# A reordered way in, way out and routing in an attention and expert kernel

## The chip, the cores and the metric

The kernel runs on one core of one Trainium2 chip. The metric is the device time of one execution in microseconds (us); lower is better.

## What is computed

The reference is a transformer block on x of 4 x 1024 tokens by 256, in float32: a modulated attention-like layer, then a mixture of 8 experts with 2 choices a token. Cut to what matters:

```
mod = (silu(c) @ wmod) -> sa, ca, ga, sb, cb, gb            # six rows of 256 for each batch
ga, gb = kept at least 0.25 away from zero
h = layernorm(x) * (1 + ca) + sa
q, v, gate = h @ Wq.T, h @ Wv.T, silu(h @ Wg.T)
y = q * scan(lam, v);  y = layernorm(y) * gamma + beta
x = x + ga * ((y * gate) @ Wo.T)
h = layernorm(x) * (1 + cb) + sb
logits = h @ Wg + bg;  top 2 of 8, with a softmax over the two
pos = place of each choice in its expert's buffer; those beyond capacity 1229 are dropped
out = x + gb * sum over choices of gate * (gelu(rows @ W1 + b1) @ W2 + b2)
```

## The kernel before

Tokens are worked in 16 groups of 256 (GROUPS, two tiles of 128). The order on every engine is written out by hand, with semaphores. Every product in float32 is made of three products of a high and a low half (lines 337 to 339), so every operand is split: ScalarE copies the high half (names in hi), VectorE subtracts to get the low half (lo).

**Way in.** SyncE's queue (q1) loads groups 0 and 1 of X, the four attention matrices in one transfer (wraw, 8 KB to a partition), small rows, then X's groups 2 to 7; ScalarE's queue (q10) loads wm in two parts. TensorE makes the modulation's columns from the first part (line 878), turns the normed x (line 894), makes the gate's row (L886) and begins the values of group 0. Behind them lie h_rows (L706), h_hi, h_lo (L1327).

**Steps 0 to 15.** In step s TensorE makes values and queries of group s, turns the normed y of s-1, the normed x of s+1, makes the logits of s-4, turns y of s, makes the gates of s, turns h2 of s-3, and makes the outputs of s-1. VectorE runs scans (states, L1296), y_product, gated, y_stats, z_lo, means, h_lo, residual (L1335) and the statistics of x and h; GpSimd runs the second layernorm's three passes (h2_normed, h2_scaled, h2_shifted: L545, L555, L565), then rstds (L529 to L538, which turn variances into scales by a power), and at the steps in WO_STEP scaled_wo (L506), one step on scaled_wo_lo (L512), in front of rstds. Step 1 holds the three other modulation rows (other_mod_rows, L1213). The first expert's W1 and W2 are split in steps 7 to 14 and after them (first_w1_hi, first_w1_lo, first_w2_hi, first_w2_lo).

**Way out.** The last group's y is normed by GpSimd and ScalarE (y_normed, L683), multiplied and split whole, and put through outputs_of; the last two groups' second layernorm is finished on VectorE (last_centred L1354, last_shifted L1365), TensorE turns them and makes logits. In its waits TensorE runs products nobody reads (spin_attention, spin).

**Routing.** select finds the best and second expert for two parts of the tiles: the first TA = 24 tiles, then 8. Then counts, places and one-hot matrices (L1463 to L1502), from which TensorE makes tables of token numbers; token_numbers (L1507 to L1513) of the first expert let GpSimd gather its rows (s_first counts the first two tiles), and the remaining one-hots (others) precede TensorE's first product of an expert.

```
for n in range(1, J // JC):
    others(n)
```

**Experts.** For each of 8 experts three chunks of tiles: rows turned, up (W1), gelu, down (W2), scatter with addition; the next expert's weights are loaded by load_weights, W2 first, as soon as the raw buffers are free.

## Time and profile before

| | us |
|---|---|
| median of 3 runs (613.38 to 615.53) | 615.24 |
| the profiled execution | 613.9 |
| its span | 612.1 |
| PE busy (share of the span) | 566.5 (93%) |
| DVE busy | 458.3 (75%) |
| POOL busy | 340.3 (56%) |
| ACT busy | 270.0 (44%) |

PE is TensorE's matmuls, DVE VectorE, ACT ScalarE, POOL GpSimd. The profile is of one execution on the chip. Busy shares are means over stages with different limits, so each stage has to be read by itself.

### The profile page before, as it was taken

What the parts mean: (1) busy time and instruction counts of PE and PEld (TensorE: products, weight loads), DVE (VectorE), ACT (ScalarE), POOL (GpSimd) and SP (SyncE); (2) the same over time, 40 slices, a digit from 0 to 9 for tenths busy, and PEclk for the clock granted to TensorE, in tenths of its full rate; (3) what the DMA queues carried; (4) which work ended last, traced back from release to release, by engine and by line L of the source; (5) the groups of instructions that cost most, each with busy time, mean ns of one, the idle gap of its engine ahead of it and who ended that gap; (6) DMA issues with size and microseconds to landing.
All of it is one profiled execution on the core that took longest, in us unless ns stands there. A gap on an engine that the chain in (4) does not pass through costs nothing.

```text
span 612.1 us, 11801 instructions
## 1 busy us (share of the span) xinstructions
PE 566.5 (93%) x4156; PEld 535.7 (88%) x4157; DVE 458.3 (75%) x1083; ACT 270.0 (44%) x485; POOL 340.3 (56%) x360
## 2 busy tenths in 40 slices
PE   3878999999885899999999999999999999999993
PEld 2767989999764799899999989989989989998993
DVE  1788889998889687786777688876679765786643
ACT  3646688767423554252334262444234423244200
POOL 5249787877743716545545657455565653442333
PEclk9999999999996999999999999999999999999998
DMA  7447362352272726634734755664484652332222
GB/s 244 138 113 246 116 234 87 104 167 77 96 232 28 200 69 135 153 61 80 206 87 78 187 135 90 161 148 79 95 227 78 156 137 47 73 75 27 27 28 35
DMA packets 54322, 72.76 MB, mean 119 GB/s; under 512 B 9064, under 2 KB 45804, under 8 KB 54000
## 3 DMA queue, kind: packets, MB, share of 16 engines
q0 software_dynamic: 17488, 31.16, 26.1%
q1 hardware_dynamic: 35936, 39.16, 20.2%
q10 hardware_dynamic: 832, 1.58, 0.8%
q8 instruction: 40, 0.66, 0.4%
q14 instruction: 26, 0.21, 0.1%
HBM read 47.84 MB, written 24.04 MB: 117 GB/s over the span
## 4 chain that ended last, share of the span: by engine, by line
PE 61%; DVE 9%; issue 1%; ACT 1%; DVEq 0%; ACTq 0%
PE psum L337 19%; PE psum L339 19%; PE psum L338 19%; PE psum L1070 3%; DVE glo L1607 2%; DVE W1lo L1590 1%; DVE ghi L1605 1%; DVE ohlo L1491 1%; PE psum L950 1%; DVE ohcp L1502 1%; DVE yu L1575 1%; DVE oheq L1499 1%; ACT hThi L819 0%; PE psum L894 0%; PE psum L972 0%
## 5 line engine op out<-in xcount | busy, mean ns | idle before, releaser
L631 POOL DMA_INDIRECT out<-yb,sidx x77 | 122.3, 1588 | 174.3 <-DVE yb L1579 144.1
L828 ACT ACTIVATE g<-psum,b1c 128x512 f32<-128x512 f32 (+2 forms) x168 | 101.9, 612 | 125.8 <-PE psum L339 121.6
L337 PE MATMUL psum<-W2hi,ghi 128*128 128x256 f32 (+1 forms) x536 | 151.8, 283 | 0.7 <-DVE yu L1575 0.7
L339 PE MATMUL psum<-W2hi,glo 128*128 128x256 f32 (+1 forms) x536 | 151.5, 283 | 0.0
L338 PE MATMUL psum<-W2lo,ghi 128*128 128x256 f32 (+1 forms) x536 | 151.2, 282 | 0.0
L337 PE MATMUL psum<-hThi,W1hi 128*128 128x384 f32 (+3 forms) x344 | 120.2, 349 | 1.8 <-DVE hTlo L1546 1.5
L338 PE MATMUL psum<-hTlo,W1hi 128*128 128x384 f32 (+3 forms) x344 | 117.7, 342 | 0.0
L339 PE MATMUL psum<-hThi,W1lo 128*128 128x384 f32 (+3 forms) x344 | 117.7, 342 | 0.0
L616 POOL DMA_INDIRECT xg<-token_rows,gidx x80 | 90.8, 1135 | 33.6 <-issue 33.0
L1607 DVE TENSOR_TENSOR glo<-g,ghi 128x512 fp32r<-128x512 f32 (+2 forms) x168 | 100.8, 600 | 5.8
L337 PEld LDWEIGHTS psum<-W2hi,ghi 128*128 128x128 f32 (+1 forms) x536 | 101.1, 189 | 1.5 <-DVE yu L1575 1.3
L338 PEld LDWEIGHTS psum<-W2lo,ghi 128*128 128x128 f32 (+1 forms) x536 | 101.2, 189 | 0.2
L339 PEld LDWEIGHTS psum<-W2hi,glo 128*128 128x128 f32 (+1 forms) x536 | 101.0, 188 | 0.0
L1575 DVE TENSOR_TENSOR yu<-psum,b2r 128x256 f32<-128x256 f32 x80 | 33.7, 422 | 70.4 <-PE psum L339 63.9
L1605 DVE CAST ghi<-g 128x512 fp32r<-128x512 f32 (+2 forms) x168 | 66.0, 393 | 26.3 <-ACT g L828 24.9
L337 PEld LDWEIGHTS psum<-hThi,W1hi 128*128 128x128 f32 x344 | 64.9, 189 | 6.5 <-issue 2.1
L339 PEld LDWEIGHTS psum<-hThi,W1lo 128*128 128x128 f32 x344 | 64.8, 188 | 4.8
L338 PEld LDWEIGHTS psum<-hTlo,W1hi 128*128 128x128 f32 x344 | 64.9, 189 | 4.2
L819 ACT ACTIVATE hThi<-psum 128x384 fp32r<-128x384 f32 (+2 forms) x46 | 20.8, 507 | 81.9 <-PE psum L1070 58.5
L337 PE MATMUL psum<-hhi,whi 128*128 128x256 f32 x192 | 55.1, 287 | 1.6 <-DVE hlo L1327 0.9
L339 PE MATMUL psum<-hhi,wlo 128*128 128x256 f32 x192 | 53.5, 279 | 0.0
L338 PE MATMUL psum<-hlo,whi 128*128 128x256 f32 x192 | 53.5, 279 | 0.0
(182 smaller groups left out, 971.8 us busy)
## 6 DMA issues: line engine op xcount, KB each, us to landing
W1raw<-w SPq DMA_DIRECT2D x8, 1024.0 KB, 5.4
W2raw<-w SPq DMA_DIRECT2D x8, 1024.0 KB, 5.8
X<-x SPq DMA_DIRECT2D x16, 256.0 KB, 3.4
out<-x SPq DMA_DIRECT2D x16, 256.0 KB, 2.2
token_rows<-GB SPq DMA_DIRECT2D x16, 256.0 KB, 3.0
token_rows<-h SPq DMA_DIRECT2D x16, 256.0 KB, 2.4
out<-zeros SPq DMA_DIRECT2D x1, 1280.0 KB, 5.8
xg<-token_rows,gidx POOLq DMA_INDIRECT x80, 3.8
```

The costliest lines, as they stand in the source:

```text
L337: eng.matmul(dst, lh, rh, start=(i == 0), stop=False)
L338: eng.matmul(dst, lh, rl, start=False, stop=False)
L339: mm = eng.matmul(dst, ll, rh, start=False, stop=(i == n - 1))
L616: pool.indirect_dma_start(out=xg[o][:, t, :], out_offset=None, in_=rows_dram, in_offset=bass.IndirectOffsetOnAxis(ap=gidx[:, e, t:t + 1].b ...
L631: pool.indirect_dma_start(out=out, out_offset=bass.IndirectOffsetOnAxis(ap=sidx[:, e, t:t + 1].bitcast(U32), axis=0), in_=yb[:, t, :], in_ ...
L819: act.activation(hThi[:, k, at(o, c)], psum[:, 6 + k, 0:n], ACT.Copy).then_inc(s_thi, 1)
L828: act.activation(g32[m % NG][:, 0:n], psum[:, m % 4, 0:n], ACT.Gelu_apprx_tanh, bias=b1c[:, e, m:m + 1]).then_inc(s_gelu, 1)
L950: mm = pe.matmul(logits_at(g)[:, t * E:(t + 1) * E], h2T[g % 2][:, k, t * P:(t + 1) * P], rw[:, k, :], start=(k == 0), stop=(k == KD - 1))
L1070: tr = pe.transpose(psum[:, 6 + k, i * P:(i + 1) * P], xg[o][:, t0 + i, k * P:(k + 1) * P], ident[:])
L1575: v.tensor_tensor(u[0:M, :], psum[0:M, 4 + (TILES_BEFORE[c] + i) % 2, 0:D], b2r[0:M, e, :], ALU.add).then_inc(s_yu, 1)
L1605: v.tensor_copy(ghi[:, m, at(o, c)], g32[m % NG][:, 0:n]).then_inc(s_ghi, 1)
L1607: v.tensor_tensor(glo[:, m, at(o, c)], g32[m % NG][:, 0:n], f32(ghi[:, m, at(o, c)]), ALU.subtract)\
```

## The change

It reorders three stretches and leaves the arithmetic of the block as it is.

- **Loads.** The attention matrices come as four transfers of 2 KB a partition, between the loads of X (values' matrix, queries', gates', output's), and wm in three parts. VectorE takes the low halves of the first two before the modulation's columns, and the statistics of group 2 ahead of step 0.
- **Modulation rows.** Two rows are made ahead of step 0 (one product of 512 columns), one in step 0, one in step 1; ScalarE copies two of them.
- **GpSimd in the steps.** From step 2 on rstds stands ahead of scaled_wo_lo, and WO_STEP has 3 for 2.
- **Way out.** The last y is normed on VectorE, after one power on GpSimd; the last group is multiplied, split and put through its outputs by halves into another bank, right behind the outputs of group 14; both last residuals and their statistics stand ahead of last_centred.
- **Routing.** The parts are 18 and 14 tiles; pieces of select stand in steps 12 to 14. The first expert's W1 and W2 are split here: high halves on ScalarE before the first one-hots, W1's low half on VectorE between token_numbers and others, W2's low half in place of tables, which follow. The second expert's weights are loaded once the first two tiles are gathered. The products that nobody reads are 8 and 16 of 128 columns, where they were 6 and 12 of 512.

```diff
-    TA = TILES - 4 * TG
+    TA = TILES - 7 * TG
...
-WO_STEP = [0, 1, 2, 5]
+WO_STEP = [0, 1, 3, 5]
...
+    def load_attn_w(w):
+        sp.dma_start(wraw[:, w], attn_wT[:, w]).then_inc(s_attnw[w], 16)
+    load_x(0, 0)
+    load_attn_w(1)
+    load_x(1, 1)
+    load_attn_w(0)
+    load_x(2, 0)
+    load_attn_w(2)
     for dst, src in ((gcol, ln_gamma), (bcol, ln_beta), (rw, router_w), (rb, router_b.partition_broadcast(P)),
                      (b1c, b1)):
...
+    load_attn_w(3)
+    for g in range(3, XFIRST):
...
+    sp.wait_ge(s_modr2, 2)
...
+    sp.wait_ge(s_first, 16 * FIRST)
+    load_w1(1)
+    load_w2(1)
     for e in range(2, E):
-        load_weights(e)
+        load_w2(e)
+        load_w1(e)
...
+    def last_root(n, kind, g):
+        k = KIND[kind]
+        pool.wait_ge(s_ve, n)
+        if kind == "y":
+            pool.wait_ge(s_yn, TG * (g - 1))
+        pool.tensor_tensor(rs[g % 2][:, k], ve[g % 2][:, k], neghalf[:, k], ALU.pow).then_inc(s_root, 1)
...
+        if s == 1:
+            scaled_wo_lo(0)
+        if s == GROUPS - 1:
+            last_root(1, "y", s)
+        rstds(s)
+        if s > 1 and s - 1 in WO_STEP:
             scaled_wo_lo(WO_STEP.index(s - 1))
-        rstds(s)
         if s in WO_STEP:
             scaled_wo(WO_STEP.index(s))
...
+    last_root(2, "h", GROUPS - 2)
+    last_root(3, "h", GROUPS - 1)
...
+    act.dma_start(wm[:, :, 2 * D:4 * D], wmod_k[:, :, 2 * D:4 * D]).then_inc(s_modga_in, 16)
+    act.dma_start(wm[:, :, 4 * D:], wmod_k[:, :, 4 * D:]).then_inc(s_modrest_in, 16)
...
+        for k in range(KD):
+            act.wait_ge(s_lz, k + 1)
+            act.activation(zghi[g % 2][:, k, :], zg[g % 2][:, k, :], ACT.Copy).then_inc(s_lzhi, 1)
...
+    attn_w_hi(1)
     x_normed(0)
-    act.wait_ge(s_attnw, 16)
-    for w in (1, 0, 2):
-        act.activation(whi[:, w], wraw[:, w], ACT.Copy).then_inc(s_whi, 1)
+    attn_w_hi(0)
+    attn_w_hi(2)
...
-        if 7 <= s < 9:
-            first_w1_hi(s - 7)
-        if 9 <= s < 11:
-            first_w2_hi(s - 9)
...
+        if s == 0:
+            act.wait_ge(s_modrow, 1)
+            act.activation(modr[:, 1, :], psum[0:B, BO, D:2 * D], ACT.Identity).then_inc(s_modr2, 1)
+        if s == 1:
+            act.wait_ge(s_modps, 2)
+            act.activation(modr[:, 2, :], psum[0:B, BH, 0:D], ACT.Identity, bias=1.0).then_inc(s_modr2, 1)
...
+    for i in range(KD):
+        first_w1_hi(i)
+    for i in range(2):
+        first_w2_hi(i)
...
-            if c == 0 and not last:
+            if c == (1 if first else 0) and not last:
...
-    mod_rows(BO, 2, 1).then_inc(s_modps, 1)
+    pe.wait_ge(s_modga_in, 16)
+    mod_rows(BO, 2, 2).then_inc(s_modps, 1)
...
+        if s == 0:
+            pe.wait_ge(s_modrest_in, 16)
+            mod_rows(BH, 4, 1)
         if s == 1:
-            pe.wait_ge(s_modrow, 1)
-            mod_rows(BO, 3, 1)
-            mod_rows(BH, 4, 2).then_inc(s_modps, 1)
+            mod_rows(BH, 5, 1, D).then_inc(s_modps, 1)
...
-    spin_attention(8, BX)
+    spin_attention(7, BX)
     turn_yn(GROUPS - 1)
+    spin_attention(1, BX)
     outputs_of(GROUPS - 2)
+    last_outputs()
     logits(GROUPS - 4)
-    pe.wait_ge(s_gate, GROUPS)
-    spin_attention(2)
-    outputs_of(GROUPS - 1)
...
-            pe.matmul(psum[:, BG, :], W1hi[:, 0, 0:P], W1hi[:, 0, 0:512], start=True, stop=True)
-    pe.wait_ge(s_w1hi, 1)
-    spin(6)
+            pe.matmul(psum[:, BY, 0:P], ident[:], ident[:], start=True, stop=True)
+    spin(8)
...
-    spin(12)
+    spin(16)
...
+    def variance(kind, g):
+        v.wait_ge(s_mv[kind], TG * (g + 1))
+        k = KIND[kind]
+        v.tensor_scalar(ve[g % 2][:, k], mv[g % 2][:, k, :, 1], EPS, None, ALU.add).then_inc(s_ve, 1)
...
+        v.wait_ge(s_root, 1)
+        v.wait_ge(s_ynT, g - 1)
+        for t in range(TG):
+            v.tensor_scalar(yn[q][:, t, :], bank(BY)[:, t, :], mv[q][:, k, t, 0:1], rs[q][:, k, t:t + 1],
+                            ALU.subtract, ALU.mult).then_inc(s_yn, 1)
...
+        v.wait_ge(s_zghi, g - 1)
+        for k in range(KD):
+            v.wait_ge(s_z, KD * g + k + 1)
+            v.tensor_tensor(zg[q][:, k, :], z[q][:, k, :], gate[q][:, k, :], ALU.mult).then_inc(s_lz, 1)
...
+    attn_w_lo(0, 1)
+    attn_w_lo(1, 0)
...
-    attn_w_lo()
+    attn_w_lo(2, 2)
+    x_stats(2)
+    means("x", 2)
...
-            other_mod_rows()
-        if 8 <= s < 12:
-            first_w1_lo((s - 8) // 2, s % 2)
-        if 12 <= s:
-            first_w2_lo(s - 12)
+            second_gate_row()
+        if s == GROUPS - 4:
+            best(GATE_PARTS[0], 0)
+        if s == GROUPS - 3:
+            first_of_best(GATE_PARTS[0], 0)
+        if s == GROUPS - 2:
+            best(GATE_PARTS[0], 1)
...
+    variance("y", GROUPS - 1)
     gated(GROUPS - 2)
+    last_y_normed()
     z_lo(GROUPS - 2)
-    select(GATE_PARTS[0], 0)
-    first_w2_lo(3)
-    gated(GROUPS - 1)
+    last_gated()
+    last_z_lo()
     residual(GROUPS - 2)
-    z_lo(GROUPS - 1)
     h_stats(GROUPS - 2)
     means("h", GROUPS - 2)
-    last_centred(GROUPS - 2)
+    variance("h", GROUPS - 2)
     residual(GROUPS - 1)
     h_stats(GROUPS - 1)
     means("h", GROUPS - 1)
+    variance("h", GROUPS - 1)
+    last_centred(GROUPS - 2)
     last_shifted(GROUPS - 2)
     last_centred(GROUPS - 1)
     last_shifted(GROUPS - 1)
     logits_in(GROUPS - 4)
     logits_in(GROUPS - 3)
-    select(GATE_PARTS[0], 1)
+    first_of_best(GATE_PARTS[0], 1)
...
     token_numbers(2, slice(0, ET))
+    for k in range(KD):
+        first_w1_lo(k)
...
-            tables()
+            for i in range(2):
+                first_w2_lo(i)
             for k in range(KD):
                 v.wait_ge(s_thi, k + 1)
                 v.tensor_tensor(hTlo[:, k, at(o, c, FIRST * P)], psum[:, 6 + k, FIRST * P:n],
                                 f32(hThi[:, k, at(o, c, FIRST * P)]), ALU.subtract).then_inc(s_tlo, 1)
+            tables()
```

How the instructions moved, at three places. First GpSimd from step 2 into step 3, before: wos and wolo are the scaled output matrix and its low half, xn and h the second layernorm's passes, ve to nr the rstds.

```order
L506 TENSOR_TENSOR wos<-wraw,MB 128x256 x2
L545 TENSOR_SCALAR xn_0<-x_0,nm,rs 128x256 x2
L555 TENSOR_TENSOR xn_0<-xn_0,MB 128x256 x2
L565 TENSOR_TENSOR h_0<-xn_0,MB 128x256 x2
L512 TENSOR_TENSOR wolo<-wos,wohi 128x512
L529 TENSOR_SCALAR ve<-mv 128x6
L532 TENSOR_SCALAR nm<-mv 128x6
L534 TENSOR_TENSOR rs<-ve,neghalf 128x6
L538 TENSOR_TENSOR nr<-nm,rs 128x4
```

Now:

```order
L533 TENSOR_TENSOR wolo<-wos,wohi 128x512
L572 TENSOR_SCALAR xn_0<-x_0,nm,rs 128x256 x2
L582 TENSOR_TENSOR xn_0<-xn_0,MB 128x256 x2
L592 TENSOR_TENSOR h_0<-xn_0,MB 128x256 x2
L550 TENSOR_SCALAR ve<-mv 128x6
L551 TENSOR_SCALAR nm<-mv 128x6
L553 TENSOR_TENSOR rs<-ve,neghalf 128x6
L557 TENSOR_TENSOR nr<-nm,rs 128x4
L527 TENSOR_TENSOR wos<-wraw,MB 128x256 x2
```

The low half has left its place between the layernorm's passes and rstds for one right behind the earlier rstds, and the scaling of the next matrix has gone behind the later one.

Second VectorE behind the last statistics of y, before (zg and zglo: the gated product and its low half; rm, rt and OH: select; x: residual):

```order
L1269 BN_AGGR mv<-st_y 128x2 x2
L1313 TENSOR_TENSOR zg<-z,gate 128x512
L1320 TENSOR_TENSOR zglo<-zg,zghi 128x512
L1251 TENSOR_REDUCE rm_m<-LG 128x24
L1252 TENSOR_TENSOR rt_eq<-LG,rm_m 128x192
L1253 TENSOR_TENSOR rt_sc<-rt_eq,erank 128x192
L1254 TENSOR_REDUCE rm_i<-rt_sc 128x24
L1255 TENSOR_TENSOR OH<-rt_sc,rm_i 128x192
L1379 TENSOR_TENSOR W2lo<-W2raw,W2hi 128x512
L1313 TENSOR_TENSOR zg<-z,gate 128x512
L1335 TENSOR_TENSOR x_0<-X,psum 128x512
L1320 TENSOR_TENSOR zglo<-zg,zghi 128x512
```

Now:

```order
L1338 BN_AGGR mv<-st_y 128x2 x2
L1417 TENSOR_SCALAR ve<-mv 128x2
L1382 TENSOR_TENSOR zg<-z,gate 128x512
L1426 TENSOR_SCALAR yn<-psum,mv,rs 128x256 x2
L1389 TENSOR_TENSOR zglo<-zg,zghi 128x512
L1437 TENSOR_TENSOR zg<-z,gate 128x256 x2
L1446 TENSOR_TENSOR zglo<-zg,zghi 128x256 x2
L1404 TENSOR_TENSOR x_0<-X,psum 128x512
L1329 BN_STATS st_h<-x_0 128x6 x2
L1338 BN_AGGR mv<-st_h 128x2 x2
L1417 TENSOR_SCALAR ve<-mv 128x2
L1404 TENSOR_TENSOR x_1<-X,psum 128x512
```

The five operations of select and the piece of W2 are gone from this place; the last y is normed here (yn), its product is made by halves, and the second residual comes before any centring.

Third VectorE between the first expert's token numbers and the other experts' one-hots, before:

```order
L1510 TENSOR_SCALAR tabi<-tabv 128x10
L1511 TENSOR_SCALAR gidx<-tabi 128x10
L1513 TENSOR_SCALAR tabe<-psum 128x10
L1499 TENSOR_TENSOR oheq<-iob,col 128x560
L1502 TENSOR_TENSOR ohcp<-oheq,jp 128x560
```

Now:

```order
L1621 TENSOR_SCALAR gidx<-tabi 128x10
L1623 TENSOR_SCALAR tabe<-psum 128x10
L1477 TENSOR_TENSOR W1lo<-W1raw,W1hi 128x1024 x2
L1609 TENSOR_TENSOR oheq<-iob,col 128x560
L1612 TENSOR_TENSOR ohcp<-oheq,jp 128x560
```

Two subtractions of 1024 columns have come in ahead of the one-hots.

## Rows read from the trace of the kernel before

**Rows 1.** Three stretches: us, busy PE, PEld, DVE, ACT, POOL, PEclk, DMA, GB/s.
```profile
168.00:170.00 2.00, 2.00 (x10) 1.98 (x10) 1.60 (x4) 0.11 (x1) 1.10 (x2) 0.50 0.35 120
180.00:203.00 23.00, 13.72 (x148) 11.41 (x150) 19.81 (x61) 9.16 (x14) 11.25 (x12) 0.78 0.37 92
203.00:612.00 409.00, 398.27 (x2805) 382.30 (x2804) 293.20 (x649) 149.98 (x261) 206.91 (x152) 0.99 0.48 105
```

**Rows 2.** DMA queues, 5.4 to 6.6 us (packets, MB, share); the load phase.
```profile
q1 hardware_dynamic: 43, 0.35, 82.9%
q10 hardware_dynamic: 47, 0.10, 22.1%
...
0.80:13.50 12.70, 2.90 (x14) 2.93 (x14) 1.88 (x8) 5.74 (x9) 8.05 (x28) 1.00 0.85 287
```

**Rows 3.** Instructions in order of time, TensorE and ScalarE, 10 to 18 us.
```profile
10.60 3.54 PE L878 MATMUL psum<-sct,wm 128*128 128x4 f32 x16 [10.60 <-DMA wm<-wmod]
...
15.24 1.02 ACT L706 ACTIVATE h<-psum,modc 128x256 f32<-128x256 f32 x2 [3.84 <-PE psum L894]
...
17.79 0.35 PE L337 MATMUL psum<-hhi,whi 128*128 128x256 f32 x1 [0.90 <-DVE hlo L1327]
```

**Rows 4.** The same, TensorE and VectorE in step 1.
```profile
30.63 2.74 PE L886 MATMUL psum<-wm,sct 128*4 128x256 f32 x8
...
33.41 0.41 DVE L1213 TENSOR_SCALAR modr<-psum 4x256 f32<-4x256 f32 x1 [0.96 <-PE psum L886]
...
36.69 0.66 DVE L1335 TENSOR_TENSOR x<-X,psum 128x512 f32<-128x512 f32 x1
```

**Rows 5.** The same, states' scans of steps 2, 4, 8, 13; two GpSimd-affected rows.
```profile
38.98 1.35 DVE L1296 TENSOR_TENSOR_SCAN state<-lamt,state,psum 128x256 f32<-128x256 f32 x2
...
53.17 1.74 POOL L512 TENSOR_TENSOR wolo<-wos,wohi 128x512 fp32r<-128x512 f32 x1
...
57.68 1.35 DVE L1296 TENSOR_TENSOR_SCAN state<-lamt,state,psum 128x256 f32<-128x256 f32 x2
...
80.56 1.61 DVE L1327 TENSOR_TENSOR hlo<-h,hhi 128x512 fp32r<-128x512 f32 x1
...
94.01 1.35 DVE L1296 TENSOR_TENSOR_SCAN state<-lamt,state,psum 128x256 f32<-128x256 f32 x2
...
137.20 1.36 DVE L1296 TENSOR_TENSOR_SCAN state<-lamt,state,psum 128x256 f32<-128x256 f32 x2
```

**Rows 6.** The same, the last group's way out, 158 to 177 us.
```profile
158.19 0.25 DVE L1269 BATCH_NORM_AGGREGATE mv<-st_y 128x2 f32<-128x6 f32 x2 [0.17 <-DVE st_y L1260]
...
160.88 1.02 ACT L683 ACTIVATE yn<-psum,nr,rs 128x256 f32<-128x256 f32 x2 [1.10 <-POOL nr L538]
...
166.78 0.36 PE L337 MATMUL psum<-wohi,zghi 128*128 128x256 f32 x1 [1.42 <-DVE zglo L1320]
...
167.79 0.88 DVE L1354 SCALAR_TENSOR_TENSOR xn<-x,mv,MB 128x256 f32<-128x256 f32 x2
...
177.07 0.17 DVE L1340 TENSOR_TENSOR LG<-psum,rb 128x16 f32<-128x16 f32 x1 [0.91 <-PE psum L950]
```

**Rows 7.** Routing: choice of experts, W1's low half (min/median/max ns), waits.
```profile
174.45 0.36 DVE L1252 TENSOR_TENSOR rt_eq<-rt_lg,rm_m 128x192 f32<-128x192 f32 x1
...
177.60 0.23 DVE L1252 TENSOR_TENSOR rt_eq<-LG,rm_m 128x64 f32<-128x64 f32 x1
...
L1590 DVE TENSOR_TENSOR W1lo<-W1raw,W1hi x4: 1218/1220/1220, 245.5 to 298.6; 128x1024 fp32r<-128x1024 f32 x4
...
186.68 0.83 ACT L794 ACTIVATE ohcp<-oheq,pcol 128x640 bf16<-128x640 bf16 x1 [6.08 <-DVE oheq L1487]
...
202.63 0.36 PE L337 MATMUL psum<-hThi,W1hi 128*128 128x256 f32 x1 [1.52 <-DVE hTlo L1546]
```

**Rows 8.** DMA issues of the page: KB each, median us to landing.
```profile
W1raw<-w SPq DMA_DIRECT2D x8, 1024.0 KB, 5.4
X<-x SPq DMA_DIRECT2D x16, 256.0 KB, 3.4
```

168 lines of the change are left out of this document (98 added, 70 removed).

## The prediction

> **What bounds the kernel now.** I read the busy time by stretches first. From 203 us to the end TensorE is busy in 398.27 of 409.00 us, and the change touches only the first microseconds of that stretch: it ends when TensorE gets its first rows, plus a constant. In routing (180 to 203 us) VectorE is busy in 19.81 of 23.00 us and TensorE in 13.72: a chain on VectorE sets the pace [rows 1]. So the question is by how much the first product of the first expert, at 202.63 us [rows 7], moves. I then read the timeline of each engine along the four stretches ahead of it. The sum is made against the profiled execution, 613.9 us (span 612.1), 1.3 us below the median of 615.24. What this kernel's measurement can tell from no change is about 0.5%, 3 us.
>
> **Way in.** TensorE starts at 10.60 us, when the first part of wm has landed, and the values of group 0 start at 17.79 [rows 3]. The two queues share the transfer engines packet by packet: between 5.4 and 6.6 us q1 moved 0.35 MB in 43 packets (8 KB each, wraw's) and q10 0.10 MB in 47 (2 KB each, wm's) [rows 2]. So q10 gets a fifth of the bytes because its packets are small. In 2 KB pieces wraw has packets of the size of wm's, and X's are 1 KB, so q10 gets half or more: of 0.375 MB/us, some 0.19. Its 0.5 MB then land near 6.7 us instead of 10.4. That moves the columns by 3.9 us, but not the start: ScalarE splits the gates' matrix ahead of h_rows, and this is the sixth large load of q1. By then 1.5 MB of each queue have to move, 3.0 MB together; the load phase moved 12.7 us at 287 GB/s, 3.6 MB [rows 2], which puts it at 11.3 to 12.3 us. Its copy of 512 columns is put at 0.6 us, and from the first h row to the first values the trace has 17.79 - 15.24 = 2.55 us [rows 3]. So values start between 14.5 and 15.6; with the statistics of group 2 now ahead of h_lo on VectorE I take the late end, 15.8. **-2.0** (ends -3.3 and 0). The double gate product costs four units of 256 columns, 1.8 us at 2.4 GHz by step 1's six units in 2.74 [rows 4], 3.7 at 1.2; begun near 11.3 it is done by 15.0 and hides behind this.
>
> The Trainium skill, DMA: Bandwidth & Descriptors, section Bandwidth, says against this part to batch transfers to 1 MiB or more for 75% of peak, with about 2 us fixed for each; were four quarters served one after another, its formula would make 10.4 us of them where one load takes 4.4, an estimate. The rival on serial loads below prices this from rows.
>
> **Steps 0 and 1.** Step 0 loses two statistics on VectorE and gains one unit, 0.46 us, on TensorE, in a gap: **-0.2** (-0.6 to +0.5). In step 1 TensorE now runs one unit for six, so the rows are there 5 x 0.46 = 2.3 us earlier. VectorE waited 0.96 us for them at 33.41, then had seven small operations to 36.69, where the residual starts [rows 4]. The wait goes, and two copies (two of the seven, each hiding 0.34) go to ScalarE: 0.96 + 0.68 = **-1.6** (-3 to -0.5). What is late next is VectorE's own queue. The row's broadcast and all that follows on SyncE's queue move with it; two more loads of X stand there ahead of the store of group 1's residual, which costs nothing as the residual that reuses its buffer comes two steps later.
>
> **Steps 2 to 15.** Scans start at 38.98 (step 2), 57.68 (4), 94.01 (8) and 137.20 (13) [rows 5]. The five steps between the last two make 8.64 us each; the two before step 4 made 18.70, the four before step 8 made 36.33 against 34.56 at that pace. The excess lies where GpSimd's wolo, 1.74 us, stands in front of rstds (53.17) and slows VectorE beside it: h_lo took 1.61 us at 80.56, where a residual of the same 512 columns takes 0.66 [rows 4, 5]. Behind rstds it delays neither the scales nor, in step 2, the gated product. I take 0.7 us back in steps 2 and 3 and the 1.8 in steps 4 to 7: **-2.5** (-4.5 to 0). Steps 8 to 14 lose seven pieces of weights on VectorE and get select's, of much the same length, where VectorE waits for the outputs anyway: **-0.3** (-2 to +1).
>
> **Way out.** Before, the last variance of y was there at 158.44, yn started at 160.88 after four operations of GpSimd, and the outputs of group 15 at 166.78, behind select, W2's piece and whole-tile splits [rows 6]. Now one power stays on GpSimd; I put yn on VectorE 1.3 us earlier, at 159.6 (0.7 to 1.7 earlier). From there yn, turn, half z, gated, high, low are put at 3.7 us, where it took 5.9: outputs at 163.3. That is 3.5 us. The tail from there to the last logits (177.07) has one centring of 0.88 us more in its chain [rows 6]; against that, TensorE's clock stood at 0.50, that is 1.2 GHz, from 168 to 170 us [rows 1], after its wait of 1.42 us at 166.78, and without that wait half a microsecond comes back. **-3.0** (-5.5 to -1).
>
> **Routing.** Eleven operations of the second part see 112 columns for 64. One costs 0.23 us at 64 and 0.36 at 192 [rows 7], so 0.05 more each: **+0.5**. ScalarE's four copies, 4.2 us, fit into its idle time of 6.08 before 186.68 [rows 7]; without that cover they would cost what they exceed it by. W1's low half stands in the middle of VectorE's chain, ahead of seven pairs of one-hots for which ScalarE, TensorE and the first h split wait in turn up to 202.63: two of 1.22 us [rows 7], nothing hides them, **+2.4** (+2.4 to +4.9). W2's low half and tables change places behind it: 2.4 us each, no difference. The second expert's loads come later but long before they are read; ScalarE's W2 copies of chunk 1 meet an idle engine. 0 (-0.5 to +1).
>
> GpSimd issues gathers just then. The Trainium skill, GPSIMD Engine Reference, section Key points, says that GpSimd shares its SBUF interfaces with VectorE operations that have two SBUF inputs, as this subtraction has; by that rule the term would be up to twice 2.4 us. For GpSimd's arithmetic the trace agrees (h_lo above); the 1.22 us are of a stretch where it issued DMAs.
>
> **The sum.** -2.0 -0.2 -1.6 -2.5 -0.3 -3.0 +0.5 +2.4 = -6.7 us, so 607.2 against 613.9. The runs shown reach from 0.5 below the profiled one to 1.6 above; I add 0.5: **607.7 us**.
>
> **Rivals.**
> 1. Serial loads: the pieces share nothing and come one behind another. Six large loads at the 3.4 us that a load of X takes [rows 8] put the gates' matrix at 21 us and the values at 24.5, 6.7 later in place of 2.0 earlier: 607.7 + 8.7 = 616.4, no change. Against: while one X load lands both queues kept moving 0.45 MB in 1.2 us [rows 2]. 3%.
> 2. The steps keep their pace, since TensorE, VectorE and GpSimd are all near full there and another loop of 8.6 to 9 us takes over, and the way in gives 1 us: 607.7 + 2.8 + 1.0 = 611.5. For: GpSimd's load is moved, not cut. 14%.
> 3. VectorE's subtractions are slowed twofold by GpSimd: 610.1. 8%.
> 4. Slower: the second expert's loads. They were done before the gathers; now both, 1 MB each, leave while tiles 2 to 6 are gathered. A load takes 5.4 us [rows 8]; if the gathers stand behind both in full, TensorE waits 10.8 us in chunk 0 and at chunk 1: 618.5, slower. It decides from 6.7 us of delay. Against: W2's load can't leave before its low half is made, and chunk 1's rows are wanted 6 us after the first. 4%.
> 5. More: TensorE's clock stays up through the way out, and the first values start at 14.5: 607.7 - 2.5 - 1.3 = 603.9. 14%.
> 6. It does not do what it says, the pieces only trade places within waits: 614 to 616. 4%.
>
> My forecast, 605.5 to 610, has the other 53%.
>
> **Numbers.** 603.3 to 611.7 takes in rivals 2, 3 and 5 at their values, and leaves out 1, 4, 6 and the tails, under 2 in 10. Faster by over 0.5% (below 612.2) are the forecast, 2, 3, 5: 0.89, less 0.03 for 2's tail; within 0.5% 1 and 6 and that tail; slower 4.
>
> **What would show it.** First values near 15.8 us with wm's first part near 6.7; the scan of step 2 near 35; no wait of the residual behind modr in step 1; scans of steps 2 to 8 at 8.6 to 8.9; outputs of group 15 some 3.5 us closer behind the last statistics of y, no 1.2 GHz there; the one-hots split by 2.4 us of W1lo. The forecast is wrong if the first expert's first product is not 5.5 to 8 us earlier than 202.63, or if TensorE waits for gathered rows behind it.

## The result, and the profile after

The changed kernel takes 611.61 us (median of 10 runs, 609.75 to 615.14), the kernel before beside it 615.42 (10 runs, 613.38 to 616.69): ratio 0.9953, 95% interval 0.9936 to 0.9970. That is 3.8 us by the medians; the profiled execution took 611.16 us (span 609.4) for 613.9 (span 612.1), 2.7 us less. The prediction said 607.7, twice as far from the kernel before.

Each forecast term against the two traces. A stretch runs from one scan of the states to another, as its term does; the first scan of a step stands for its start. Each column is one trace; how far a stretch moves from trace to trace stands in the experiments.

| Stretch | before | after | measured | forecast |
|---|---|---|---|---|
| start to first scan | 19.43 | 18.66 | -0.77 | -2.0 |
| step 0 | 6.67 | 6.92 | +0.25 | -0.2 |
| step 1 | 12.88 | 10.25 | -2.63 | -1.6 |
| steps 2, 3 | 18.70 | 17.53 | -1.17 | -0.7 |
| steps 4 to 7 | 36.33 | 36.72 | +0.39 | -1.8 |
| steps 8 to 14 | 60.32 | 58.95 | -1.37 | -0.3 |
| last scan to last logit | 22.74 | 22.06 | -0.68 | -3.0 |
| last logit to first expert product | 25.56 | 29.00 | +3.44 | +2.9 |
| the rest | 409.5 | 409.3 | -0.2 | 0 |

The windows view of the changed kernel, columns as in [rows 1]:
```profile
168.00:170.00 2.00, 1.78 (x15) 1.34 (x14) 0.96 (x5) 1.01 (x3) 0.00 (x0) 1.00 0.66 222
170.00:172.00 2.00, 2.00 (x12) 2.00 (x12) 0.73 (x4) 1.40 (x2) 0.42 (x2) 0.54 0.03 8
180.00:202.00 22.00, 12.69 (x150) 11.39 (x149) 19.12 (x44) 9.07 (x13) 9.83 (x9) 0.69 0.44 129
202.00:609.00 407.00, 396.70 (x2792) 380.75 (x2790) 293.56 (x652) 150.21 (x261) 204.47 (x149) 0.99 0.50 107
```
Behind 202 us nothing changed: TensorE is as full as before [rows 1]. The granted clock is 1.00 at 168 to 170, where it was 0.50; it falls at 170 instead, just ahead of the last logits.

The way in, in order of time; and the DMA queues at 5.4 to 6.6 us (packets, MB, share), for [rows 2, 3]:
```profile
9.01 3.54 PE L925 MATMUL psum<-sct,wm 128*128 128x4 f32 x16 [9.01 <-DMA wm<-wmod]
...
13.86 0.63 ACT L786 ACTIVATE whi<-wraw 128x512 fp32r<-128x512 f32 x1 [2.76 <-DMA wraw<-attn_wT]
14.40 1.00 ACT L737 ACTIVATE h<-psum,modc 128x256 f32<-128x256 f32 x2
...
17.02 0.36 PE L343 MATMUL psum<-hhi,whi 128*128 128x256 f32 x1 [0.18 <-DVE hlo L1396]
...
18.66 1.39 DVE L1365 TENSOR_TENSOR_SCAN state<-lamt,state,psum 128x256 f32<-128x256 f32 x2
```
```profile
q10 hardware_dynamic: 113, 0.23, 53.4%
q1 hardware_dynamic: 109, 0.11, 27.7%
```
q10 got two thirds of the bytes, 0.19 MB/us, just as forecast; wm's first part still landed at 9.01, not 6.7. ScalarE waited 2.76 us for the gates' matrix (13.86) and only then made h. TensorE made the double gate product from 13.44 to 16.85, and the values followed at 17.02.

Step 1 and the later scans of the changed kernel, for [rows 4, 5]:
```profile
31.78 0.41 DVE L1261 COPY modraw<-psum 4x256 f32<-4x256 f32 x1
...
33.54 0.67 DVE L1404 TENSOR_TENSOR x<-X,psum 128x512 f32<-128x512 f32 x1
...
35.83 1.36 DVE L1365 TENSOR_TENSOR_SCAN state<-lamt,state,psum 128x256 f32<-128x256 f32 x2
...
53.36 1.36 DVE L1365 TENSOR_TENSOR_SCAN state<-lamt,state,psum 128x256 f32<-128x256 f32 x2
...
61.35 1.30 POOL L533 TENSOR_TENSOR wolo<-wos,wohi 128x512 fp32r<-128x512 f32 x1
...
66.47 1.14 DVE L1389 TENSOR_TENSOR zglo<-zg,zghi 128x512 fp32r<-128x512 f32 x1
...
90.08 1.35 DVE L1365 TENSOR_TENSOR_SCAN state<-lamt,state,psum 128x256 f32<-128x256 f32 x2
...
102.17 0.68 DVE L1389 TENSOR_TENSOR zglo<-zg,zghi 128x512 fp32r<-128x512 f32 x1
...
132.68 1.36 DVE L1365 TENSOR_TENSOR_SCAN state<-lamt,state,psum 128x256 f32<-128x256 f32 x2
```
The row's five operations run without a wait from 31.78 to 33.54. Steps 3 to 7 take 9.10 to 9.27 us each, steps 8 to 11 8.51. The same subtraction takes 1.14 us in a long step and 0.68 in a short one.

The way out of the changed kernel, for [rows 6]:
```profile
152.85 0.25 DVE L1338 BATCH_NORM_AGGREGATE mv<-st_y 128x2 f32<-128x6 f32 x2 [0.17 <-DVE st_y L1329]
...
154.53 0.99 DVE L1426 TENSOR_SCALAR yn<-psum,mv,rs 128x256 f32<-128x256 f32 x2 [0.60 <-POOL rs L565]
...
158.37 1.73 DVE L1446 TENSOR_TENSOR zglo<-zg,zghi 128x256 fp32r<-128x256 f32 x2
159.35 0.36 PE L1031 MATMUL psum<-wohi,zghi 128*128 128x256 f32 x1 [1.46 <-DVE zglo L1446]
...
164.10 0.88 DVE L1460 SCALAR_TENSOR_TENSOR xn<-x,mv,MB 128x256 f32<-128x256 f32 x2
...
166.92 0.88 DVE L1471 SCALAR_TENSOR_TENSOR h<-xn,rs,MB 128x256 f32<-128x256 f32 x2
...
171.09 0.17 DVE L1410 TENSOR_TENSOR LG<-psum,rb 128x16 f32<-128x16 f32 x1 [2.06 <-PE psum L1000]
```
and two operations of the kernel before, the residual of group 14 and the last shift:
```profile
164.77 0.68 DVE L1335 TENSOR_TENSOR x<-X,psum 128x512 f32<-128x512 f32 x1
...
172.72 0.88 DVE L1365 SCALAR_TENSOR_TENSOR h<-xn,rs,MB 128x256 f32<-128x256 f32 x2
```
From the last variance of y to yn 1.43 us for 2.44 before, to the outputs 6.25 for 8.34, so 2.1 of the forecast 3.5; the two halves of the subtraction take 1.73 us. From the outputs to the last logit it is 11.74 for 10.29, and from the outputs to the last shift of h2 7.57 for 5.94.

Routing, for [rows 7]:
```profile
171.68 0.27 DVE L1314 TENSOR_TENSOR rt_eq<-LG,rm_m 128x112 f32<-128x112 f32 x1
...
188.53 2.41 DVE L1477 TENSOR_TENSOR W1lo<-W1raw,W1hi 128x1024 fp32r<-128x1024 f32 x2
...
191.34 0.76 ACT L844 ACTIVATE ohcp<-oheq,pcol 128x560 bf16<-128x560 bf16 x1 [3.18 <-DVE oheq L1609]
...
200.09 0.36 PE L343 MATMUL psum<-hThi,W1hi 128*128 128x256 f32 x1 [1.35 <-DVE hTlo L1658]
```
ScalarE waits 3.18 us for a one-hot behind W1's low half; before, W1's low half was made in the steps and not here. The first product comes 2.54 us earlier than before, under the 5.5 that the prediction set as its limit.

### The profile page after: what moved, and what is told of

Its sections match the earlier page's. It is cut to its first block, busy times and chain, and to the rows that moved or that the text cites. A ratio compares the mean times of both kernels' runs of the same rounds, so it can differ in the third digit from the quotient of the medians.

```text
span 609.4 us, 11867 instructions
## 1 busy us (share of the span) xinstructions
PE 571.7 (94%) x4187; PEld 540.3 (89%) x4187; DVE 455.9 (75%) x1084; ACT 270.9 (44%) x486; POOL 337.9 (55%) x358
## 4 chain that ended last, share of the span: by engine, by line
PE 63%; DVE 10%; issue 2%; POOL 1%; ACT 1%; DVEq 0%; ACTq 0%; POOLq 0%
PE psum L343 20%; PE psum L345 19%; PE psum L344 19%; PE psum L1137 3%; DVE glo L1721 2%; DVE W1lo L1704 1%; DVE ghi L1719 1%; PE psum L1124 1%; DVE ohlo L1601 1%; PE psum L941 1%; PE psum L1000 1%; DVE yu L1689 1%; ACT hThi L866 0%; DVE W1lo L1477 0%; DVE csum L1579 0%
## 5 line engine op out<-in xcount | busy, mean ns | idle before, releaser
L866 ACT ACTIVATE hThi<-psum 128x384 fp32r<-128x384 f32 (+2 forms) x46 | 20.8, 507 | 79.8 <-PE psum L1137 56.4
```

Of the source, the lines that this page charges most:

```text
L866: act.activation(hThi[:, k, at(o, c)], psum[:, 6 + k, 0:n], ACT.Copy).then_inc(s_thi, 1)
```

## The experiments

Fourteen kernels, all but one timed in five rounds beside the kernel before on the same chip; ratios are to that. All start from the changed kernel except the second run of the kernel before. The table has the landmarks of each trace in us: first scan, second scan, scan of step 2 to step 8, of 8 to 15, last scan to last logit, logit to first expert product. From that product to the end it is 409.3 to 410.4 us in all (411.1 in e11, which leaves work out).

| Run | median | ratio, interval | 1st | 2nd | 2-8 | 8-15 | to logit | to product |
|---|---|---|---|---|---|---|---|---|
| before | | | 19.43 | 26.10 | 55.03 | 60.32 | 22.74 | 25.56 |
| after | 611.61 | 0.9953 (0.9936-0.9970) | 18.66 | 25.58 | 54.25 | 58.95 | 22.06 | 29.00 |
| e1 | 611.91 | 0.9945 (0.9926-0.9964) | 18.87 | 27.12 | 54.30 | 58.94 | 21.71 | 28.38 |
| e2 | 611.64 | 0.9940 (0.9922-0.9957) | 19.48 | 27.05 | 52.98 | 60.83 | 21.71 | 28.38 |
| e3 | 609.64 | 0.9914 (0.9891-0.9938) | 18.70 | 25.62 | 54.26 | 59.69 | 21.72 | 26.14 |
| e4 | 609.72 | 0.9905 (0.9889-0.9921) | 17.50 | 24.41 | 54.26 | 58.96 | 21.10 | 28.98 |
| e5 | 610.26 | 0.9907 (0.9885-0.9930) | 18.99 | 25.91 | 54.24 | 58.95 | 21.72 | 28.36 |
| e6 | 614.23 | 0.9974 (0.9954-0.9993) | 18.52 | 25.43 | 54.24 | 58.94 | 26.00 | 28.38 |
| e7 | 610.29 | 0.9912 (0.9889-0.9935) | 18.58 | 25.49 | 54.25 | 58.89 | 21.69 | 28.61 |
| e8 | 616.99 | one run | 20.61 | 28.34 | 55.00 | 60.36 | 22.74 | 26.56 |
| e9 | 609.05 | 0.9900 (0.9884-0.9916) | 18.03 | 24.88 | 54.25 | 59.63 | 22.42 | 26.03 |
| e10 | 608.64 | 0.9892 (0.9875-0.9909) | 18.10 | 25.00 | 54.26 | 59.63 | 21.73 | 26.42 |
| e11 | 609.89 | 0.9913 (0.9897-0.9929) | 18.04 | 24.96 | 51.79 | 58.93 | 21.72 | 28.31 |
| e12 | 611.34 | 0.9941 (0.9925-0.9956) | 18.70 | 25.62 | 55.18 | 58.89 | 21.71 | 28.38 |
| e13 | 607.96 | 0.9888 (0.9859-0.9916) | 17.55 | 24.45 | 54.42 | 59.70 | 21.48 | 26.01 |
| e14 | 607.41 | 0.9876 (0.9848-0.9904) | 17.44 | 24.34 | 54.23 | 59.61 | 20.62 | 26.04 |

The middle of the kernel repeats to 0.1 us where the code is the same, the way in does not: so effects of the steps and of the way out are read from the traces, and only the whole from the medians. The routing stretch lies between the two: 28.31 to 28.61 us in seven traces of the same code, 29.00 in the changed kernel's own and 28.98 in e4's, and 25.56 and 26.56 in the two of the kernel before.

**e1: the way in reordered.**
```diff
             attn_w_hi(0)
-            attn_w_hi(2)
             h_rows(0)
             h_hi(0)
+            attn_w_hi(2)
...
-            mod_rows(BO, 2, 2).then_inc(s_modps, 1)
+            mod_rows(BO, 2, 1).then_inc(s_modps, 1)
```
with the other gate row's product in step 0 and VectorE's wlo of the gates behind h_lo.

> Change from the changed kernel: ScalarE rounds the gates' matrix after the first h, not before it, and the two gate rows are two products of 256 columns, the second one in step 0. Theory (the way in missed its forecast because ScalarE stood in front of the matrix that landed at 13.86 and because the double product held TensorE until 16.85): the first h starts near 13.5 instead of 14.40, the first values near 16.1 instead of 17.02, the first scan near 17.8 instead of 18.66; the time falls by 0.6 to 0.9 us, to about 610.8. Rival (the loads bind: whatever is reordered, the next load is late): the first scan stays within 0.2 us of 18.66. Second rival: the scan starts 0.8 us earlier, but step 0 or step 1 is longer by the same, since the second gate row or the Wo pieces come no earlier, and the time stays at 611.6.

```profile
13.38 1.02 ACT L737 ACTIVATE h<-psum,modc 128x256 f32<-128x256 f32 x2 [2.57 <-PE psum L942]
...
15.93 0.55 PE L343 MATMUL psum<-hhi,whi 128*128 128x256 f32 x1 [0.90 <-DVE hlo L1398]
16.28 0.41 PE L344 MATMUL psum<-hlo,whi 128*128 128x256 f32 x1
...
19.91 0.29 PE L343 MATMUL psum<-hhi,whi 128*128 128x256 f32 x1
```
ScalarE and VectorE did what the theory says: h at 13.38, values at 15.93, 1.1 us earlier than after. But TensorE, which had stood idle for 0.90 us, made the products of step 0 at 0.41 to 0.42 us each until 19.8 where the changed kernel's took 0.28, with the granted column at 1.00 throughout. Step 0 took 8.25 us for 6.92, and the second scan came at 27.12. The second rival named the stretch, not the cause.

The slow products are not shown to come from the new order. With the changed kernel's own order they ran slowly until 20.8 us in e2 and 17.7 in e5, with the kernel before's until 22.9 in e8; and waits of TensorE as long or longer ahead of the values (0.90 us in the kernel before, 1.09 in e6) left them at 0.28. With the dummy products of e7, behind which they were fast in every trace, the new order gives first scans at 17.44 to 18.10 (e9, e10, e13, e14) for 18.58 in e7.

**e2: Wo in halves, in GpSimd's wait.**
```diff
-                rstds(s)
-                if s > 1 and s - 1 in WO_STEP:
-                    scaled_wo_lo(WO_STEP.index(s - 1))
+                if s in WO_HALVES:
+                    wo_half(*WO_HALVES[s])
+                rstds(s)
```

> Change from the changed kernel: the gated output matrices of batches 1 to 3 are made in halves (0.7 us each), one a step in steps 1 to 12, ahead of the inverse roots, where GpSimd waits about 1.0 us for the y statistics, instead of whole pieces (1.3 to 1.4 us) behind the inverse roots, where the next group's h2 queues behind them. Theory (steps 3 to 7 stayed at 9.1 to 9.27 because of those pieces): every step from 3 on takes 8.5 to 8.6, as steps 8 to 13 do, which is 5 steps by 0.6, so -3.0 us, to about 608.6. Rival (another loop of some 9.1 us holds these steps, such as the loads that share the DMA engines): steps 3 to 7 stay over 9.0 and the time moves by less than 0.5 us. Second rival (the gap is not free): steps 8 to 12 go from 8.51 to over 8.8 and eat what steps 3 to 7 give.

```profile
103.19 1.15 DVE L1402 TENSOR_TENSOR zglo<-zg,zghi 128x512 fp32r<-128x512 f32 x1
```
```profile
103.04 0.74 POOL L535 TENSOR_TENSOR wos<-wraw,MB 128x256 f32<-128x256 f32 x1
```
The second rival is right. Steps 3 to 7 sum to 44.65 us for 45.93, steps 8 to 12 to 44.48 for 42.60. GpSimd's 0.74 us cost VectorE's subtraction beside it 0.47 (1.15 for 0.68), and VectorE is in the loop. GpSimd's idle time was not free for operations with two inputs.

**e3: W1 split in steps 7 to 11 again.**
```diff
+                if 7 <= s < 9:
+                    first_w1_hi(s - 7)
...
+                if 8 <= s < 12:
+                    first_w1_lo((s - 8) // 2, s % 2)
...
-            for k in range(KD):
-                first_w1_lo(k)
```

> Change from the changed kernel: the first expert's W1 is split in steps 7 to 11, as in the kernel before, W2 still in routing. Theory (W1's low half is 2.41 us in the VectorE chain from the last logit to the first expert product): that stretch shrinks from 29.0 to about 26.7 us, steps 8 to 11 grow by at most 0.15 us each, the time falls by 1.8 to 2.3 us, to about 609.5. Rival (the gathered rows or TensorE's slot products would hold the first expert anyway): the stretch shrinks by less than 1 us. Second rival (the split in the steps costs what it cost before): steps 8 to 11 grow by 0.4 us each, and the time stays.

Logit to product takes 26.14 us for 28.38 in the traces whose clock behaved alike (29.00 in after's): 2.24 us, so W1's low half was priced right at 2.4. Steps 8 to 14 grow by 0.74 us (59.69 for 58.95). So W1 in routing is worse by 1.5 us than W1 in the steps.

**e4: group 13's GpSimd passes in one column.** It leaves the other 255 columns of that group's h2 unscaled and unshifted, so it prices the passes and is no kernel to use.
```diff
+                w = D if g < LAST_H2 - 1 else 1
...
-                    pool.tensor_tensor(xn2[q][:, t, :], xn2[q][:, t, :], MB[:, g // GPB, 2, :], ALU.mult)\
+                    pool.tensor_tensor(xn2[q][:, t, 0:w], xn2[q][:, t, 0:w], MB[:, g // GPB, 2, 0:w], ALU.mult)\
```

> Change from the changed kernel: group 13's normalized h2 is scaled and shifted in one column only, which leaves 255 of 256 columns of that group's h2 as they were (a price by leaving work out). Its four GpSimd passes of 0.7 to 0.9 us lay at 157.3 to 160.7, beside VectorE's products and subtractions of the last group. Theory (these run slowly because both engines read SBUF): the two halves of the product take 1.0 us or less instead of 1.36, those of the subtraction 1.0 to 1.1 instead of 1.73, and the last logit comes 0.8 to 1.2 us earlier against the last scan; the time falls by about 1 us. Rival (the 1.73 us are waits for ScalarE's rounding between the halves): the subtraction stays over 1.5 us and the time moves by less than 0.3 us.

```profile
155.82 0.83 DVE L1439 TENSOR_TENSOR zg<-z,gate 128x256 f32<-128x256 f32 x2 [0.84 <-ACT z L727]
157.22 0.76 DVE L1448 TENSOR_TENSOR zglo<-zg,zghi 128x256 fp32r<-128x256 f32 x2 [0.57 <-ACT zghi L760]
...
168.97 0.17 DVE L1412 TENSOR_TENSOR LG<-psum,rb 128x16 f32<-128x16 f32 x1 [2.05 <-PE psum L1002]
```
The product falls from 1.36 to 0.83 us, the subtraction from 1.73 to 0.76, scan to logit from 22.06 to 21.10 with the clock falling just ahead of the last logits in both (at 170 and at 168 us). VectorE's two operations had been slowed to 1.6 and 2.3 times. The Trainium skill, GPSIMD Engine Reference, section Key points, has GpSimd share its SBUF interfaces with VectorE operations of two SBUF inputs: the trace agrees, 1.73 us beside the passes, 0.76 without.

**e5: more dummy products in the way out.**
```diff
             outputs_of(GROUPS - 2)
+            spin_attention(5, BX)
             last_outputs()
...
-            spin_attention(4, BY)
+            spin_attention(6, BY)
             turn_h2(GROUPS - 2)
-            spin_attention(2, BY)
+            spin_attention(3, BY)
```

> Change from the changed kernel: eight more dummy products of 512 columns on TensorE in the way out (5 before the last group's outputs, 2 and 1 around the last turns), in its idle time. In the changed kernel's trace the granted clock fell to 0.54 at 170 to 172, so the last logits took 1.43 us instead of 1.06 and the counts 0.61 instead of 0.38 each; in the trace with W1 split in the steps it did not fall there (1.00 from 166 to 184) with the same TensorE program. Theory (the fall depends on how idle TensorE was before it, and more products keep it up): the clock stays 1.00 from 166 to 178, the stretch from the last scan to the last logit is at most 21.7 us instead of 22.06, and from there to the first expert product 28.4 instead of 29.0; about -0.9 us. Rival (the fall comes from run to run, whatever TensorE does in its idle time): the clock falls here as well, or falls later, and the time stays within 0.3 us or is longer by the products that stand in the way.

The clock stayed at 1.00 from 160 to 180 us; scan to logit 21.72, logit to product 28.36, as expected. But e1, e2 and e3 have 21.71 to 21.72 with the changed kernel's TensorE program. So a fall at 170 comes in some executions only, and costs, by the changed kernel's trace, 0.35 us ahead of the logit and 0.6 behind it. The six runs here lie within 1.4 us (609.41 to 610.81) where the changed kernel's ten spread over 5.4, but the six of e12, without more dummies, lie within 0.9. So the rival, that the fall comes from run to run, stands.

**e6: group 13's passes later.**
```diff
             h2_normed(LAST_H2 - 1)
+            pool.wait_ge(s_lzlo, KD)
             h2_scaled(LAST_H2 - 1)
-            h2_shifted(LAST_H2 - 1)
             last_root(2, "h", GROUPS - 2)
+            h2_shifted(LAST_H2 - 1)
```

> Change from the changed kernel: GpSimd scales and shifts group 13's h2 only after VectorE's last subtraction of the last group, with the inverse root of group 14 between the two; nothing is left out. Leaving those passes out gave 0.76 instead of 1.73 us for the subtraction and 21.10 instead of 22.06 us from the last scan to the last logit. Theory (the passes cost only by what they run beside): the subtraction takes 0.8 us, the product 0.9, and scan to logit falls by 0.7 to 0.9 us, as h2 of group 13 has over 3 us to spare; about -0.8 us. Rival (the passes now slow the residual, the statistics or the centred h2, or hold the inverse root of group 14): what is won is given back, and scan to logit stays over 21.8.

```profile
163.18 0.66 PE L942 MATMUL psum<-ident,h 128*128 128x128 f32 x4 [1.99 <-POOL h L592]
```
Windows of the same trace (columns as in [rows 1]):
```profile
162.00:164.00 2.00, 0.82 (x6) 0.78 (x7) 1.72 (x7) 0.13 (x1) 1.90 (x3) 1.00 0.02 7
164.00:166.00 2.00, 2.00 (x12) 1.58 (x11) 1.67 (x4) 0.47 (x1) 0.10 (x1) 0.75 0.96 319
166.00:168.00 2.00, 2.00 (x6) 1.51 (x7) 1.75 (x7) 0.00 (x0) 0.00 (x0) 0.50 0.98 334
```
The subtraction takes 0.76 us as in e4, and yet scan to logit is 26.00 in this execution; by the medians e6 is 2.6 us behind the changed kernel (twelve runs, 611.59 to 617.01). TensorE waited 1.99 us for group 13's h2, the granted clock fell from 1.00 to 0.50, that is 1.2 GHz, and turns, dummies and logits took up to twice as long, with the logit chain hanging on them. The rival had the loss, but on GpSimd and VectorE; it came on TensorE.

**e7: TensorE kept busy ahead of the columns.**
```diff
+            for _ in range(28):
+                pe.matmul(psum[:, BN, 0:P], ident[:], ident[:], start=True, stop=True)
             mod_columns()
```

> Change from the changed kernel: 28 dummy products of the 128x128 identity on TensorE ahead of the modulation columns, while it waits for their matrix (to 7.5 to 9.0 us in the traces so far). In all traces the columns' 16 products take 3.54 us, and in two of five the first values ran at 0.41 to 0.42 us a product until 19.8 and 20.8 where the others ran at 0.28. Theory (TensorE is slow there because it had stood idle, though the granted column says 1.00): the columns take about 1.8 us, the double gate product 1.7 to 2 instead of 3.4 to 3.6, the values run at 0.28 from the first, and the first scan comes at 16.5 to 17.5; -1.5 us. Rival (the matrices' landing sets the way in): the products are faster and the first scan stays within 0.3 us, since ScalarE waits for the gates' matrix until 13.3 to 13.9. Second rival (the dummies run slowly to 9.9 and hold the columns): the first scan is later by up to 1 us.

```profile
1.93 8.17 PE L1045 MATMUL psum<-ident 128*128 128x128 f32 x56 [1.93 <-POOL state L490]
9.94 1.85 PE L925 MATMUL psum<-sct,wm 128*128 128x4 f32 x16
...
16.94 0.36 PE L343 MATMUL psum<-hhi,whi 128*128 128x256 f32 x1 [2.85 <-DVE hlo L1398]
```
The columns take 1.85 us for 3.54. TensorE then waits 2.85 us, since ScalarE waits for the gates' matrix, here until 13.78: the first rival is right on the trace, the first scan is where it was. The time is 610.29 (609.79 to 611.42), and the median is under the changed kernel's all the same; that the slow products of e1 no longer come in any execution would explain it, which six runs and one trace don't show.

**e8: the kernel before again.**

> The kernel before, unchanged, for a second trace of its way in. With the same code of the way in, four traces of the changed kernel and its variants had the first scan at 17.50, 18.66, 18.70 and 19.48, and the second at 24.41 to 27.05. Theory (the way in varies by some 2 us from run to run in the kernel before too, with the landing of the matrices and TensorE's speed): the second scan is over 0.5 us away from 26.10. Rival (only the new order of loads varies): it is within 0.3 us of 26.10; the rest of the steps repeats to 0.1 us in either case.

First scan 20.61 and second 28.34 for 19.43 and 26.10, all else within 0.1 us up to the last logit; the products of step 0 ran at 0.41. The theory holds. From the last logit to the first expert product it is 26.56 us for 25.56, and TensorE's row shows what came late, the gathered rows, for which it had no wait in the first trace:
```profile
203.87 0.66 PE L1079 MATMUL psum<-ident,xg 128*128 128x128 f32 x4 [0.96 <-DMA xg<-token_rows,gidx]
```
Over the nine traces whose way in is the changed kernel's up to the columns and without dummies (after, e2 to e6, e11, e12, and e1 to its columns) TensorE's first product, when wm's first part is there, starts at 7.48 to 9.01; in the two of the kernel before at 10.60 and 10.47.

**e9 and e10: all parts together, with and without group 13 moved.** The parts are those of e3, e6 and e7, with attn_w_hi(2) behind h_hi(0) as in e1 and dummies in the way out as in e5; e9 has eight more ahead of group 13's turn. They write the bank in which the logits of group 12 lie, so that group's choice of experts is changed in e9.

> From the changed kernel: W1 split in steps 7 to 11; 28 dummy products ahead of the modulation columns; the gates' matrix rounded after the first h; group 13's scaling and shifting after the last subtraction; and dummy products in TensorE's waits of the way out (4 before the last outputs, 8 before group 13's turn, 2 and 1 more later). When group 13 was moved alone, the subtraction did fall to 0.76 us, but TensorE stood idle for 1.99 us at 161.2, the granted clock fell to 0.50 from 166 on, and the last logit came 26.00 us after the last scan. Theory (that fall came from the wait, and products in it prevent it): scan to last logit 20.8 to 21.2, W1 out of routing -2.3, the first scan at 17.5 to 18 as h no longer waits for the gates' matrix; together about -5 us from 611.6: 606 to 607. Rival (the clock falls whatever is put there, as group 13's h2 comes late): scan to logit over 24 and the time over 609.

> The same as the kernel with all parts, but group 13's scaling and shifting stand where the changed kernel has them, and the dummy products of the way out are those of the run with more of them. Theory: scan to last logit 21.7, the rest as in the kernel with all parts; about 607.3, 0.7 us behind it. Rival (group 13's move brings the clock down in some executions): this one is as fast or faster, and its runs lie closer together.

Both missed their sums. e10 came to 608.64 for 607.3: W1 and the way in as expected, the steps 0.7 more for W1, which that sum had left out. It is as fast as e9 or faster (0.9892 and 0.9900), as its rival said, but not for the rival's reason, as e9's trace shows no fall of the clock ahead of the last turns. In e9 the clock held until 170 us, yet scan to logit was 22.42 for 20.8 to 21.2 and the time 609.05 for 606 to 607. Its TensorE rows:
```profile
165.28 1.64 PE L1041 MATMUL psum<-whi 128*128 128x512 f32 x6
166.76 0.60 PE L942 MATMUL psum<-ident,h 128*128 128x128 f32 x4
```
Group 14's h2 was there at 164.79; six dummies stood in front of its turn.

**e11: Wo's pieces of batches 1 to 3 in one column.** scaled_wo and scaled_wo_lo get the width 1 for b > 0, and the outputs read wolo[:, 0].

> Change from the changed kernel: GpSimd's products and subtractions for the gated output matrices of batches 1 to 3 touch one column of 512 only, and the low half of batch 0's matrix serves all batches (a price by leaving work out). Theory (steps 3 to 7 are 9.1 to 9.27 us because of GpSimd's pieces of 1.3 to 1.4 us, behind which h2 is late and runs beside VectorE's product and subtraction of z: 1.10 and 1.14 us in a step of 9.1, 0.79 and 0.68 in a step of 8.51): steps 3 to 7 take 8.5 to 8.6, z's two operations 0.8 and 0.7, and the time falls by 2.8 to 3.2 us. Rival (the loads of the steps, or ScalarE's rounding of Wo, make them long): steps 3 to 7 stay above 8.9.

**e12: the Wo order of before.**
```diff
-        WO_STEP = [0, 1, 3, 5]
+        WO_STEP = [0, 1, 2, 5]
...
-                if s == 1:
-                    scaled_wo_lo(0)
+                if s - 1 in WO_STEP:
+                    scaled_wo_lo(WO_STEP.index(s - 1))
```
with scaled_wo_lo behind rstds taken out.

> Change from the changed kernel: the Wo pieces in the steps and in the order of the kernel before: the low half ahead of the inverse roots, batches in steps 0, 1, 2 and 5. Theory (a piece costs some 0.6 to 0.7 us wherever it stands, so the new order saves nothing from step 3 on): steps 3 to 7 sum to 45.5 to 46.5 as in the two kernels (45.93 after, 46.07 before), steps 1 and 2 to 18.6 to 19.2 instead of 18.57; the time stays within 0.6 us. Rival (the new order was worth the 0.7 us and more that the prediction gave it): the time rises by over 1 us, in steps 2 and 3.

Without the pieces (e11) steps 3 to 7 take 8.50, 8.76, 8.50, 9.20 and 8.51: 43.47 for 45.93, so the pieces cost 2.46 us there; what holds steps 4 and 6 is open. The time fell by 1.7 us and not by the 2.8 to 3.2 expected; behind the first expert product e11 takes 1.8 us more (411.1 for 409.3). With before's order (e12) steps 2 and 3 take 18.88 and steps 4 to 7 36.30, before's own 18.70 and 36.33 to 0.2 us. So the new order is what changed the steps: -1.35 in 2 and 3, +0.42 in 4 to 7. The time can't tell the two orders apart (0.9941 and 0.9953), as the theory said; steps 1 and 2 sum to 19.37, a little over its bound.

**e13 and e14: fewer dummies, and the last turn ahead of logits.** Both are e9 with fewer dummies (3, 8, 2, 2, 3 and 2), and those ahead of group 13's turn in another bank, so the values of the block are left as they are; e14, against e13:
```diff
             spin_attention(3, BY)
-            logits(GROUPS - 2)
             turn_h2(GROUPS - 1)
-            spin_attention(2, BY)
+            logits(GROUPS - 2)
             logits(GROUPS - 1)
```

> The kernel with all parts, with fewer dummy products in the way out: 3 before the last outputs, 8 before group 13's turn, then 2, 2, 3 and 2. In the earlier run group 14's turn came 1.97 us after its h2 (164.79 to 166.76), behind six of them. Theory (that turn and the chain behind it were held by the dummies): the turn of group 14 starts at most 1 us after its h2, scan to last logit takes 21.1 to 21.5, as in the run that left group 13's passes out (21.10), and the time is about 608. Rival (the clock falls with the fewer products): 0.5 before 170 and scan to logit over 23.

> The same with the turn of the last group ahead of the logits of group 14, without the two dummy products between them. Theory (the last logit waits for TensorE's order, a turn that stands behind other logits): scan to last logit 20.4 to 20.8, 0.7 us under the version without the swap, about 607.3. Rival (VectorE's last h2 comes so late, at 17.8 us after the scan, that the turn would wait for it and the logits of group 14 behind the turn): the same as without the swap or up to 0.5 us more.

TensorE and VectorE in e14:
```profile
157.49 0.76 DVE L1450 TENSOR_TENSOR zglo<-zg,zghi 128x256 fp32r<-128x256 f32 x2 [0.28 <-ACT zghi L759]
...
166.64 0.63 PE L942 MATMUL psum<-ident,h 128*128 128x128 f32 x4
...
169.05 0.17 DVE L1414 TENSOR_TENSOR LG<-psum,rb 128x16 f32<-128x16 f32 x1 [0.78 <-PE psum L1001]
```
Scan to logit 21.48 and 20.62: moving group 13 gives 0.23 us against the usual 21.71, the swap 0.86 more. The move gives less than the 0.96 of e4, where group 13's h2 was not only out of VectorE's way but also done sooner. The swap without the move was not run, so what it would give alone is open. e14 is the fastest, 607.41 us, 0.9876 (0.9848 to 0.9904), against 0.9953 (0.9936 to 0.9970) for the changed kernel: better than both kernels, and the intervals don't meet. e13 took 9.78 us in step 4, once; that stays unexplained.

## Why the prediction was wrong

**What held:** routing's +2.9 (3.44 measured; 2.8 against e1's 28.38), the constant rest, the cover for ScalarE's copies, step 1's mechanism. Forecast and measured sum differ by 4 us, and three terms make most of it: the way out (2.3), steps 4 to 7 (2.2) and the way in (1.2), with step 0 and routing 0.5 each; step 1 and steps 8 to 14 gave 1.0 each beyond their terms, steps 2 and 3 0.5.

**Way in, -2.0 forecast, -0.77 measured.** The step that failed is "Their 0.5 MB then land near 6.7 us". The rate was right, and q10 had moved 0.50 MB by 7 us (0.02, 0.10, 0.17 and 0.21 in 2 to 4, 4 to 5, 5 to 6 and 6 to 7). But TensorE could start only 2.0 us after that volume had passed through the queue; in the kernel before, 0.52 MB had moved by 9 us and the start was at 10.60. The term was bytes over rate, with nothing behind the last byte; what the 2.0 us went into no view shows. The gates' matrix landed at 13.86, not 11.3 to 12.3, and ScalarE stood in front of it, as the prediction's chain had it: h 0.75 us late by e1 (13.38 for 14.40, on columns that began 0.27 earlier). The double gate product, which was to be done by 15.0 and hidden, began at 13.44 behind the late columns and ended at 16.85, 0.17 us ahead of the values. One trace of each kernel can't weigh this term: the first scan lies at 17.50 to 19.48 for the same code, and twice at 19.43 and 20.61 before. The means, 18.57 of eight (after, e2 to e6, e11, e12) and 20.02 of two, differ by 1.45.

**Steps 0 and 1.** Step 0's +0.25 lies in the range given for it (-0.6 to +0.5), and no run takes it apart. Step 1's -1.6 was mis-sized for a reason which the kernel before shows, in step 1:
```profile
34.22 1.62 POOL L506 TENSOR_TENSOR wos<-wraw,MB 128x256 f32<-128x256 f32 x2
```
```profile
34.42 0.81 DVE L1197 SCALAR_TENSOR_TENSOR mag<-modraw 4x256 f32<-4x256 f32 x1
35.27 0.71 DVE L1200 TENSOR_SCALAR mag<-mag 4x256 f32<-4x256 f32 x1
```
Two of the row's operations ran beside GpSimd's product and took 0.81 and 0.71 us; now that all run 2 us earlier, they take 0.40 and 0.28. That is 0.84 of the 0.99 us beyond 0.96 + 0.68.

**Steps 4 to 7, -1.8 forecast, +0.39 measured.** The step "The excess lies where GpSimd's wolo stands in front of rstds" took a place for a cause. The cause is the piece itself: it costs about the same wherever it stands (e11 without pieces 43.47 us in steps 3 to 7, 45.93 with them, 46.06 in before's order in e12). In the changed kernel it pushes GpSimd's h2 chain against VectorE's product and subtraction (1.10 and 1.14 us in step 5, 0.79 and 0.68 in step 9). A long step follows a step with a piece late in it: before, none stood in step 4, and step 5 took 8.50; now one stands late in each of steps 2 to 6, and all of 3 to 7 take 9.1 to 9.3. This was rival 2's argument, "GpSimd's load is moved, not cut", though not its loop of 8.6 to 9 us. That its 611.5 is also the time that came out is in part chance: it kept the way out at -3.0, 2.3 us too much, and gave steps 2 to 14 nothing, where they gave 2.15 us.

**Steps 8 to 14, -0.3 forecast, -1.37 measured.** The seven pieces were not hidden by the wait for the outputs: e3 puts four of them, with ScalarE's two copies, back for 0.74 us. The other half of the 1.37 no run takes apart.

**Way out, -3.0 forecast, -0.68 measured.** yn came 1.0 us earlier for 1.3. Then "From there yn, turn, half z, gated, high, low are put at 3.7 us" failed, which took 4.8. Of that 0.4 is VectorE beside group 13's passes, as the same way took 4.40 without them (e4); the rest was put too short. That slowing is rival 3's mechanism, but on z and not on W1, and it reaches into the tail, for 1.0 us in all (e4). The tail was put at one centring (0.88) less half a microsecond for the clock, and it is 1.45 longer: 0.55 from those passes (11.19 for 11.74 us in e4) and 0.35 from the clock, which fell at 170. The remaining half microsecond fits VectorE's order, which no run tests by itself: the residual of group 14, which before lay ahead of the last subtraction (164.77), now stands behind it, and the outputs start behind the subtraction's first half, with the second still to do. Rival 5 had the clock stay up; in this trace it did not, in most others it did, for 1.0 us and not 2.5. What remained was TensorE's order, 0.86 (e14).

**Routing**: the terms held as far as the traces can tell, since the kernel before took 25.56 and 26.56 us there, which makes it +3.44 or +2.44 by the changed kernel's own trace. The price of W1's low half was the largest cost that the change brings; at 2.24 us it takes back a third of what the other stretches gave (6.6 us).

## What to carry to other kernels

- An operation with two SBUF inputs on GpSimd is priced by what it runs beside on VectorE, not by GpSimd's own idle time: moving it moves the cost, and in these runs no new place for the pieces saved what leaving them out did.
- Whoever lengthens a wait of TensorE must ask what its clock does next: 1.99 us of waiting cost 4.3 us in e6's trace (2.6 by the medians), and with dummy products in that wait (e9, e13) the clock held until the last turns. But dummies in front of a real product are a queue too.
- Take several traces of a way in before a term of it is weighed. A load's volume divided by its rate gave when the bytes had passed; the start that waited for them came 1.6 to 2.0 us later.

## What the runs showed of the hardware that was not expected

- With the granted column at 1.00, TensorE's products in the first 23 us run at either of two speeds: 0.28 or 0.41 to 0.42 us for 256 columns, and 3.54 or 1.85 us for the sixteen of the columns. 8.1 us of dummy products put all of them at the fast one, in all five traces that have them (e7, e9, e10, e13, e14). Without dummies it turned at 17.7 (e5), 19.8 (e1), 20.8 (e2) or 22.9 us (e8), or ahead of the values. The granted column does not tell the two apart. The Trainium skill, TensorE: Matmul & The Clock Gate, Part 1, says that an idle TensorE runs at 1.2 GHz and that activity releases it to 2.4; the traces agree, as the columns take 1.85 us behind the dummies of e7 and 3.54 in e1, where TensorE had only waited.
- The product that waits for wm's first part started 1.6 to 2.0 us after its queue had moved that volume (0.50 MB by 7 us, start at 9.01; before, 0.52 MB by 9, start at 10.60).
- VectorE's operations of 4 partitions by 256 slow down beside GpSimd as well: 0.40 to 0.81 and 0.28 to 0.71 us.
